# Decays in place of the forget gates in two buffer sets, with splits and loads reordered

### What does this kernel compute?

```python
xn = layernorm(x)
gate, xa = split(xn @ w_in.T)
xc = causal_conv4(xa) + b_conv
forget, inp = split(xc @ w_gates.T + b_gates)
alpha = exp(-8 * softplus(forget_base) * sigmoid(forget))
u = sqrt(1 - alpha**2 + 1e-6) * sigmoid(inp) * xc
h[t] = alpha[t] * h[t-1] + u[t]
s = (gelu(gate) * h) @ w_out.T
sel = argmax_n(xn @ sel_w + sel_b)             # 8 candidates for each output
g = silu((xn @ comp_w[n].T + comp_b[n]) picked by sel)
out = x + s * g
```

### What does the change do?

It does four things. (1) In the gate stage the decay alpha is written over the forget gate, which has two sets of four slots; the scan writes over u, so Z holds only the square-root factor times xc; both products u of a pair of tiles are computed ahead of its scans. (2) At the start of a half, ScalarE splits weights up to twelve units ahead within the first four steps, and the statistics matmuls of the second tile come one unit later. (3) The x of the fourth tile lands in a place of its own, xl, which is the address of qt2, in the half that the output products have just left; it is moved to its usual slots by the centering. (4) Loads of gg, g and x are issued at other points of SyncE's order.

```diff
+        with nc.sbuf_tensor("xl", [P, 16 * TT], F32) as xl:
+            pass
         qt2 = sb("qt2", [P, 16 * TT], F32R)
...
+        def XL(t, k):
+            return cols(xl, 8 + k) if t == 3 else HB(t, k)
...
-        def SF(j):
-            return slot((4, 9, 14, 15)[j])
+        def SF(k, j):
+            return slot(((4, 9, 14, 15), (0, 1, 5, 6))[k // 2 % 2][j])
-        def AL(j):
-            return slot((0, 1, 5, 6)[j])
...
             def load_hb(t, k):
                 h, tt = divmod(t, 2)
                 if h == 1 and tt == 0:
                     if k == 0:
-                        sync.wait_ge(v_scan, 16)
-                if h == 1 and tt == 1:
-                    if k < 2:
-                        sync.wait_ge(a_r, 3)
-                    else:
-                        sync.wait_ge(d_out[5 + (k - 2) // 2], 32)
-                sync.dma_start(out=HB(t, k), in_=tile(xT, k, t)).then_inc(d_hb[8 * tt + k], 16)
+                        sync.wait_ge(v_y, 16)
+                if t == 3 and k == 0:
+                    sync.wait_ge(mm, GEND[W30[0] + 7])
+                sync.dma_start(out=XL(t, k), in_=tile(xT, k, t)).then_inc(d_hb[8 * tt + k], 16)
...
             def load_x(q):
                 elif BUF_X[q] < 2:
-                    sync.wait_ge(a_e2, 16 * (h + 1))
+                    sync.wait_ge(v_scan, 16 * h + 12)
                 elif BUF_X[q] < 6:
                     sync.wait_ge(p_bx, 16 * (h + 1))
                 elif BUF_X[q] < 10:
+                    sync.wait_ge(v_u, 16 * (h + 1))
+                elif BUF_X[q] < 14:
+                    sync.wait_ge(v_scan, 16 * (h + 1))
+                else:
                     sync.wait_ge(v_y, 16 * (h + 1))
-                else:
-                    sync.wait_ge(v_scan, 16 * (h + 1))
...
                     if h == 1 or v >= NR:
                         load_w(V0[h] + v)
-                    if h == 1 and v < 2:
-                        for q in range(10 + 3 * v, 13 + 3 * v):
+                    if h == 1 and v < 4:
+                        for q in (8 + 2 * v, 9 + 2 * v):
+                            load_g(q)
                             load_x(q)
-                    if h == 1 and v == 4:
+                    if h == 1 and v == 5:
                         for k in range(KC):
                             load_hb(3, k)
...
                     if v in (11, 15, 19):
                         for q in range(v - 7, v - 3):
                             load_xc(r + q)
+                        load_gg(r + v - 9)
+                        load_gg(r + v - 8)
                     if v in (14, 18, 22):
-                        load_gg(r + v - 10)
-                        load_gg(r + v - 9)
-                    if v in (12, 16, 20):
                         load_gg(r + v - 10)
                         load_gg(r + v - 9)
...
-                        for q in range(6, 10):
+                        for q in range(6, 8 + 8 * h):
                             load_g(r + q)
                             load_x(r + q)
-                        for q in range(10, 16):
-                            load_g(r + q)
-                if h == 1:
-                    for q in range(26, 32):
-                        load_x(q)
...
-                    if u == V0[h] + 4:
+                    if u == V0[h] + 5:
                         ln_rows(2 * h + 1)
...
             def evict_gate(u):
                     if kind == "f":
-                        if k >= 2:
-                            scalar.wait_ge(a_e2, r - 3)
+                        if k >= 4:
+                            scalar.wait_ge(v_scan, r - 7)
+                        elif k >= 2:
+                            scalar.wait_ge(d_gs[j], 64 * (h + 1))
...
-                        scalar.activation(SF(j), src, AF.Sigmoid,
+                        scalar.activation(SF(k, j), src, AF.Sigmoid,
...
                         else:
-                            scalar.wait_ge(v_scan, r - 3)
+                            scalar.wait_ge(v_y, r - 3)
+                            if tt == 0:
+                                scalar.wait_ge(v_scan, r - 2)
                         scalar.activation(SI(j), src, AF.Sigmoid,
...
             def decay(h, k, tt):
                 if k < 2:
-                    scalar.wait_ge(d_gs[j], 64 * (h + 1))
                     scalar.wait_ge(v_xc, 16 * h + XORD.index((0, j)) + 1)
                 else:
-                    scalar.wait_ge(v_y, r - 2 if tt == 0 else r - 3)
-                scalar.activation(AL(j), SF(j), AF.Exp,
-                                  scale=ce[:, k:k + 1]).then_inc(a_al, 1)
-                scalar.activation(Z(j), SF(j), AF.Exp,
+                    scalar.wait_ge(v_u, r - 3)
+                scalar.activation(Z(j), SF(k, j), AF.Exp,
                                   scale=ce2[:, k:k + 1]).then_inc(a_e2, 1)
                 scalar.wait_ge(a_e2, r + 1)
+                scalar.activation(SF(k, j), SF(k, j), AF.Exp,
+                                  scale=ce[:, k:k + 1]).then_inc(a_al, 1)
...
                     if v < 16:
-                        if v < NR:
-                            split_b1(V0[h] + v + NR)
+                        if v < NR // 2:
+                            split_b1(V0[h] + 2 * v + NR)
+                            split_b1(V0[h] + 2 * v + NR + 1)
                         ln_step(h, v)
                         evict_gelu(h, v)
...
-                    if NR <= v < 20:
+                    if v in (2, 3):
+                        split_b1(V0[h] + 2 * v + NR)
+                        split_b1(V0[h] + 2 * v + NR + 1)
+                    elif 2 * NR <= v < 20:
                         split_b1(V0[h] + v + NR)
...
                     split_b1(u + 5)
                     store_out(0, 5)
                     ln_rstd(2)
+                    split_b1(u + 6)
                     for k in range(4):
                         ln_x1(2, k)
-                    split_b1(u + 6)
...
                 if u == V0[1] + 1:
-                    center(0, 4)
+                    center(0, 2)
                 elif u == V0[1] + 2:
-                    center(4, KC)
+                    center(2, KC)
...
             def ln_cen(t, k):
-                vector.tensor_tensor(HB(t, k), HB(t, k), S1P, OP.subtract).then_inc(v_cen, 1)
+                if t == 3 and k == 0:
+                    vector.wait_ge(a_r, 3)
+                elif t == 3 and k >= 2:
+                    vector.wait_ge(d_out[5 + (k - 2) // 2], 32)
+                vector.tensor_tensor(HB(t, k), XL(t, k), S1P, OP.subtract).then_inc(v_cen, 1)
...
+            def gated(h, k):
+                for tt in range(2):
+                    r, j = 16 * h + 2 * k + tt, 2 * (k % 2) + tt
+                    if r % 16 == 0:
+                        vector.wait_ge(v_acc, 112 * (h + 1))
+                    vector.wait_ge(a_ig, r + 1)
+                    vector.wait_ge(p_bx, r + 1)
+                    vector.tensor_tensor(SI(j), SI(j), Z(j), OP.mult).then_inc(v_u, 1)
+
             def recur(h, k, tt):
...
-                vector.wait_ge(a_ig, r + 1)
-                vector.wait_ge(p_bx, r + 1)
-                vector.tensor_tensor(SI(j), SI(j), Z(j), OP.mult).then_inc(v_u, 1)
                 vector.wait_ge(v_u, r + 1)
+                vector.wait_ge(a_al, r + 1)
...
-                vector.tensor_tensor_scan(Z(j), AL(j), SI(j), first,
+                vector.tensor_tensor_scan(SI(j), SF(k, j), SI(j), first,
                                           OP.mult, OP.add).then_inc(v_scan, 1)
...
-                vector.tensor_tensor(y, Z(j), GG(r), OP.mult).then_inc(v_y, 1)
+                vector.tensor_tensor(y, SI(j), GG(r), OP.mult).then_inc(v_y, 1)
...
                 for k in range(KC):
+                    gated(h, k)
                     for tt in range(2):
                         recur(h, k, tt)
```

More of the change, by code:

```diff
@@ L817, in ln_sq @@
                             scalar.wait_ge(v_y2, 16)
-                        scalar.activation(S2P, HB(t, k), AF.Square).then_inc(a_sq, 1)
+                        scalar.activation(S2P, XL(t, k), AF.Square).then_inc(a_sq, 1)
                         continue
@@ L824, in ln_sq @@
                         if t == 2:
-                            scalar.wait_ge(a_e2, 16)
+                            scalar.wait_ge(v_scan, 12)
                         if t == 3:
                             scalar.wait_ge(p_b2, STEP0[W30[0] + 6] + 1)
-                    scalar.activation(SQ(t, k), HB(t, k), AF.Square).then_inc(a_sq, 1)
+                    scalar.activation(SQ(t, k), XL(t, k), AF.Square).then_inc(a_sq, 1)
             def ln_rstd(t):
@@ L1141, in add_x @@
                         gpsimd.wait_ge(p_s1, n - 1)
-                        gpsimd.tensor_tensor(S1S(), S1S(), HB(t, k), OP.add).then_inc(p_s1, 1)
+                        gpsimd.tensor_tensor(S1S(), S1S(), XL(t, k), OP.add).then_inc(p_s1, 1)
                         continue
@@ L1150, in add_x @@
                         gpsimd.wait_ge(p_cen, 8)
```

(12 more changed lines are left out.)

### What did one profiled run look like?

One profiled execution on the slowest core, in us unless ns is written; L12 is line 12 of the kernel. 1 busy time (PEld: TensorE's weight loads), 2 busy tenths in 40 slices (PEclk: granted clock), 3 DMA queues, 4 the chain that ended last, 5 costly groups with the idle time before them and its releaser, 6 DMA issues.

```text
span 2385.9 us, 31880 instructions; the slowest of 8 cores (2368.8 to 2385.9 us)
## 1 busy us (share of the span) xinstructions
PE 2255.4 (95%) x9744; PEld 1846.4 (77%) x9744; DVE 1205.3 (51%) x1666; ACT 812.9 (34%) x1046; POOL 1713.7 (72%) x904
## 2 busy tenths in 40 slices
PE   4899999999999999997868999999999999999978
PEld 3678888888888888776646888888888888887857
DVE  4675453454444444435547654444444444443545
ACT  5542222223222222475245422232222222225650
POOL 5348977988988898554464588889879878984541
PEclk9899999999999999999979999999999999999989
DMA  5543222322322222624863432232232222225336
GB/s 171 143 143 98 94 97 71 106 71 89 106 71 89 98 79 73 201 87 135 249 205 120 146 111 71 94 101 71 89 107 80 81 92 84 96 98 170 133 102 215
DMA packets 94774, 270.61 MB, mean 113 GB/s; under 512 B 10512, under 2 KB 10640, under 8 KB 94608
## 3 DMA queue, kind: packets, MB, share of 16 engines
q1 hardware_dynamic: 80784, 243.40, 31.5%
q10 hardware_dynamic: 13824, 25.17, 3.0%
HBM read 234.98 MB, written 33.55 MB: 113 GB/s over the span
## 4 chain that ended last, share of the span: by engine, by line
PE 70%; DVE 7%; DMA 6%; issue 5%; POOL 5%; ACT 4%; SPq 1%; ACTq 0%; DVEq 0%; POOLq 0%
PE pg L658 20%; PE pg L660 20%; PE pg L724 14%; PE pg L727 14%; DMA wk<-ggD 2%; DMA wp<-wall 1%; POOL bc L1114 1%; POOL bx L1114 1%; DMA wc<-wall 1%; DVE wc L1400 1%; ACT bc L800 1%; DVE pg L1313 1%; DVE pg L1409 1%; DVE pg L1280 1%; DVE pg L1279 1%
## 5 line engine op out<-in xcount | busy, mean ns | idle before, releaser
L658 PE MATMUL pg<-q,bs 128*128 128x512 f32 x2272 | 892.6, 393 | 31.3 <-ACT sm L979 13.6
L660 PE MATMUL pg<-q,bs 128*128 128x512 f32 x2272 | 890.5, 392 | 0.0
L658 PEld LDWEIGHTS pg<-q,bs 128*128 128x128 f32 x2272 | 430.7, 190 | 128.7 <-issue 38.7
L1114 POOL TENSOR_TENSOR bs<-wp,bs 128x1024 fp32r<-128x1024 f32 x156 | 376.9, 2423 | 196.1 <-ACT bs L800 196.0
L660 PEld LDWEIGHTS pg<-q,bs 128*128 128x128 f32 x2272 | 430.8, 190 | 89.8
L1114 POOL TENSOR_TENSOR bc<-wc,bc 128x1024 fp32r<-128x1024 f32 x128 | 307.5, 2402 | 56.1 <-ACT bc L800 56.1
L1341 DVE SCALAR_TENSOR_TENSOR msk<-pg,selbd,sm 128x512 uint8<-128x512 f32 x192 | 144.2, 751 | 402.5 <-PE pg L660 402.1
L800 ACT ACTIVATE bs<-wp 128x1024 fp32r<-128x1024 f32 x156 | 165.2, 1059 | 533.9 <-POOL wp L1102 436.9
L800 ACT ACTIVATE bc<-wc 128x1024 fp32r<-128x1024 f32 x128 | 135.6, 1060 | 594.4 <-POOL wc L1127 516.7
L1102 POOL TENSOR_TENSOR wp<-wp 128x1024 f32<-128x1024 f32 x112 | 266.5, 2403 | 11.1 <-DMA wp<-wall 11.1
L1114 POOL TENSOR_TENSOR bx<-wc,bx 128x1024 fp32r<-128x1024 f32 (+1 forms) x128 | 233.4, 1846 | 0.0
(11 more groups left out here) (160 smaller groups left out, 3342.4 us busy)
## 6 DMA issues: line engine op xcount, KB each, us to landing
wp<-wall SPq DMA_DIRECT2D x200, 512.0 KB, 4.3
wc<-wall SPq DMA_DIRECT2D x128, 512.0 KB, 4.3
wk<-wall SPq DMA_DIRECT2D x24, 512.0 KB, 5.0
ggD<-wp ACTq DMA_DIRECT2D x32, 256.0 KB, 3.3
pcD<-sm SPq DMA_DIRECT2D x16, 512.0 KB, 3.7
gD<-sm ACTq DMA_DIRECT2D x32, 256.0 KB, 2.7
wk<-pcD SPq DMA_DIRECT2D x32, 256.0 KB, 7.1
wk<-ggD SPq DMA_DIRECT2D x32, 256.0 KB, 6.2
```

The lines of the kernel that those rows point to most:

```text
L658: tensor.matmul(bank[:, :], w1[:, k * P:(k + 1) * P], x1, start=(k == 0), stop=False)
L660: return tensor.matmul(bank[:, :], w2[:, k * P:(k + 1) * P], x2, start=False, stop=(k == KC - 1))
L1114: gpsimd.tensor_tensor(two, src, f32(one), OP.subtract).then_inc(p_b2, 1)
```

### How long did it take before?

| what | before |
|---|---|
| median of 3 runs | 2385.65 us |
| the profiled execution, its own time | 2387.48 us |
| its span (slowest core, core 1) | 2385.9 us |
| spans of the 8 cores | 2368.8 to 2385.9 us |
| TensorE busy | 2255.4 us (95%) |
| GpSimd busy | 1713.7 us (72%) |
| VectorE busy | 1205.3 us (51%) |
| ScalarE busy | 812.9 us (34%) |
| share of TensorE in the chain that ended last | 70% |

### What was predicted before the run?

TensorE, carrying 2255 of 2386 us, was taken as the bound, so only its idle stretches could be won. 26 + 4.5 + 8 = 38.5 us off 2385.65 gave 2347 us, 8 times in 10 between 2326 and 2371.

### Faster or slower?

Change in run time: -1.8%.

| what | before | after |
|---|---|---|
| median of 5 runs each | 2385.65 us | 2344.73 us |
| ratio, with its 95% interval | | 0.9823 [0.9804, 0.9842] |
| span of the slowest core in the profile | 2385.9 us (core 1) | 2342.5 us (core 3) |
| spans of the 8 cores | 2368.8 to 2385.9 us | 2326.6 to 2342.5 us |
| TensorE busy | 2255.4 us (95%) | 2263.0 us (97%) |

The change takes 40.9 us off.

What follows compares the result with a forecast made beforehand.

Steps and rivals of the forecast that it cites:

- What bounds the kernel: Whole kernel: TensorE carries 2255 of 2386 us, so only its idle stretches can be won.
- The loop in the gate units: Gate stage: decays wait for y (13.0 + 13.0 us), delaying input-gate evictions, for which TensorE waits 32.2 us; the change cuts it.
- The gg loads as a link of the loop: Gate stage: gg loads queue behind weight loads waiting for a split; y waits 29.1 us; loads move one unit forward.
- The size, 26 us from 80% of 32.2: Gate loop: 80% of TensorE's 32.2 us of waiting for input-gate evictions is won, 26 us.
- The feared coupling: Gate stage: evictions wait for y instead of the scan, which leaves some coupling; no separate size given.
- The clock, 4.5 us: Gate stage of each half: stretches with 8.84 and 8.00 busy us, at clocks 0.76 and 0.70, return to full clock.
- The layer norm of the fourth tile, 8 us of 14.8: Fourth tile's sums: earlier x and one more unit first (16 matmuls, 3.6 us) win 8 of 14.8 us waited.
- The start of the kernel, counted as nothing: First half's start: it has the same reordered splits, and nothing is counted there.
- The other side: Spread x and g loads delay output products and next weights, y-tied evictions keep the loop: about 2395 us; slower 0.09.

### Why was the prediction right?

The main cause of the measured 40.9 us is that ScalarE's decays no longer wait for y. With the gate part alone (point 1 of the change, on the old kernel), gate and output units took 379.0 us over both halves, 414.1 before and 378.2 with the whole change; with the whole change and only that wait put back, they took 402.4 us. So the gate part carries the gain in these stages, and the one wait two thirds of it. The 379.0 and 402.4 us are from another chip than the other two; the kernel before took 2392.32 to 2404.25 us there, the gate part alone 2349.18 and 2362.70 us, the change with the wait put back 2367.15 and 2370.19 us, and the rest alone (points 2 to 4, with the gate stage of before) 2373.72 to 2377.52 us.

- **What bounds the kernel**: TensorE's idle time, said the prediction. Right. Between the old and the new trace its idle time in the gate and output units, mean of the cores, goes from 48.4 to 18.9 us; over the whole span it is busy for 2263 us, 2255 before.
- **The loop in the gate units**: decays wait for y, the eviction of the input gates comes after the decays in ScalarE's order, and TensorE waits for the bank. Right: TensorE's wait for these evictions falls from 32.2 to 2.3 us; ScalarE's 26 us of waiting for y in a half is gone, and a round of four units goes from 34.4 to 29.0 us, TensorE's own pace. The Trainium skill's "Perfetto Trace Analysis", Optimization Strategy, says that a gap that repeats on the engine that should be saturated can mean too few buffers for the next tile. The trace agrees on the gap, six waits of up to 9.7 us before and two of up to 1.1 us after, but buffers alone did not close it: with the second set in place and only the decays' wait for y put back, 25.7 us of these waits were there.
- **The gg loads as a link of the loop**: right for the kernel before, wrong as part of the cut. Before, the loop ran through them: a gg load left at 1105.62 us, let y run at 1110.40 us, and through decays, eviction and weight split the next one left at 1140.02 us. But the prediction also counted the loads' move by one unit as part of the cut. The diff leaves the loads at units 14, 18 and 22 where they were, and it is these that open a round with 7.45 to 7.78 us of waiting; only the others move. After the change y still waits 30.0 us for gg, 29.1 before. With the loads in their old places and only the gate part changed, the gate units took the same 118.4 us, close to their 512 x 0.227 = 116.2 us of matmuls; with the loads moved and the gate stage of before they took 124.6 and 127.9 us, 126.9 and 127.8 before. Once the decays do not wait for y, its lateness holds TensorE up no more.
- **The size, 26 us from 80% of 32.2**: too cautious by little. Idle time in gate and output units fell by 29.5 us. The feared coupling, evictions that wait for y instead of the scan, does not show (2.3 us).
- **The clock, 4.5 us** (the two thin stretches back at full clock): somewhat small. What the four stages take over busy matmuls at 0.227 us and idle time is 17.0 us before (414.1 - 1536 x 0.227 - 48.4) and 10.6 us after (378.2 - 348.7 - 18.9), so 6.4 us came back, nearly all of it in the gate units. The two dies differ: this part goes from 17.6 to 8.7 us on cores 4 to 7 and from 16.4 to 12.7 us on cores 0 to 3. From 1155 to 1190 us, in the first half's output units, cores 0 to 3 were granted 0.80 or 0.81 and cores 4 to 7 0.85 to 0.98, and on cores 0 to 3 this part of these units grew from 4.8 to 8.6 us.
- **The layer norm of the fourth tile, 8 us of 14.8** (its x no longer waits for the output stores, and one more unit runs before its sums): near. The first 16 units of the second half went from 93.5 to 86.7 us, 6.8 us; with the rest of the change alone 86.1 us, with the gate part alone 93.6 us. The 14.8 us were the longest such wait of the eight cores (8.6 to 14.8); after, it is 2.3 us or less. It did not all come back: TensorE now reaches the fourth tile's units before its norm is done (5.4 us on core 3), so idle time in these units fell by 10.7 us (27.2 to 16.5, mean of the cores), and of that a lower granted clock took 3.9 us again, most of it on cores 0 to 3 (0.72 and 0.75 on core 3 from 1220 to 1260 us). On cores 4 to 7 alone the units went from 92.6 to 87.8 us. How much is due to the earlier x and how much to the later statistics was not tried.
- **The start of the kernel, counted as nothing**: its first 16 units took 86.1 us before and 83.1 us after, 3.0 us; small, but it was there to be read.
- **The other side** (stores and spread loads delaying the output products, 2395 us): did not come. The rest of the change alone was faster than before, 0.9924.

So no large errors cancel in the sum: 26, 4.5 and 8 us were forecast, and 29.5, 6.4 and 6.8 us came, with 3.0 us at the start. But the 80% and the 8 of 14.8 us were chosen, not worked out, and that they came so near is in part luck. The 45.7 us that came are means over the cores, whose mean span fell by 43.1 us (2377.0 to 2333.9); the other stages took 2.6 us more.

Gate part and rest alone give 1.6% and 0.8%, together more than the 1.8% of both at once; the interval of the first ratio (0.9770 to 0.9913) is wide enough to hold the difference. By stages, the gate part gave 35.1 us in gate and output units and the rest 4.3 us, both at once 35.9 us: what the rest gives there is not gained on top.

### What carries over to other kernels?

When an in-order engine writes into buffers that a later consumer frees, look for the last reader that holds them: here y held the decays' slot only because the scan's result was written into it. With that result written over u, the product u is the slot's last reader, and a 34.4 us round became 29.0 us. A long wait costs time only as long as something that the bound engine needs waits for its end: y's wait for gg stayed at 30 us and cost nothing once the loop was cut elsewhere. Compare the period of the loop with the bound engine's own work before counting a wait as a gain, and look which loads a reordering really moves. If an experiment is to show a stall of TensorE, look at the granted clock of a dense stage first, since a slower TensorE hides the stall.

### What was not expected of the hardware?

- **One die at a lower clock for a while, with TensorE busy.** After the change, from 1260 to 1300 us, all four cores of one die had a granted clock of 0.81 with TensorE busy for 39.45 to 40.00 of 40 us, while cores 4 to 7 had 0.96 to 1.00. From 1315 to 1355 us all eight had 1.00, at 39.37 to 40.00 busy us. One core of each die:

```profile
core 0: us, PE busy (x) PEld busy (x) DVE busy (x) ACT busy (x) POOL busy (x), PEclk, DMA share, GB/s
1260.00:1300.00 40.00, 40.00 (x154) 33.26 (x154) 33.29 (x41) 22.09 (x33) 15.55 (x7) 0.81 0.32 106
...
core 6: us, PE busy (x) PEld busy (x) DVE busy (x) ACT busy (x) POOL busy (x), PEclk, DMA share, GB/s
1260.00:1300.00 40.00, 40.00 (x178) 33.15 (x177) 34.54 (x44) 22.65 (x35) 15.19 (x7) 1.00 0.34 118
```

The Trainium skill, "TensorE: Matmul & The Clock Gate", Seeing it yourself, describes a limiter that takes a whole die to 13/16 of the clock, 0.81, once three of its cores run dense matmuls, and holds it there while the load lasts. The trace agrees on the figure and on the die as the unit; it differs in that from 400 to 800 us, and again from 1315 to 1355 us, with all eight cores busy, all of them had 1.00.
- **Chips differ more than the change is worth.** The kernel before took 2385.65 us on one chip and 2521.42 us on another, and there the gate part was worth 0.6% instead of 1.6%. With the gate part alone the component stage had 0.90 of the clock there, a mean of 0.81 and 1.00: on core 4 five stretches of 12 to 14 us from 708 to 781 us had 0.81 and 1.00 by turns, with TensorE busy all the time. Two of them:

```profile
708.00:722.00 14.00, 14.00 (x55) 11.60 (x54) 7.45 (x11) 2.61 (x3) 7.35 (x4) 0.81 0.25 78
724.00:737.00 13.00, 13.00 (x59) 10.76 (x58) 4.26 (x7) 3.82 (x4) 13.00 (x7) 1.00 0.23 67
```

- **A switch of ScalarE's tables costs 1.3 us.** In the trace before, the load before an input-gate eviction starts at 1133.15 us, takes 1.28 us, and the eviction starts at 1134.44 us. The Trainium skill, "ScalarE: Activation LUTs", What ACT_TABLE_LOAD costs, gives 1283 ns and a drain of about 1380 ns; the trace agrees on the first and shows no drain here.
